# Banded attention with queries and keys projected transposed, scores on 64x64 tiles and the mix by token; and the gating of the first attention in two multiplies

### Which function is being tuned?

```python
x = x + _L0_attn_ref(_layernorm(x), ...)      # gated, 16 heads, recurrent state of 64 slots
x = x + _L0_ffn_ref(_layernorm(x), ...)       # fp8-rounded linear
x = x + _L1_attn_ref(_layernorm(x), ...)      # banded attention, below
x = x + _L1_ffn_ref(_layernorm(x), ...)       # 64 experts, top 4, and two shared ones

# end of the first attention (o: output of a head, g = x @ Wg)
o = o * jax.lax.rsqrt(jnp.mean(jnp.square(o), axis=-1, keepdims=True) + EPS) * g_norm_weight
o = o * (g * jax.nn.sigmoid(g))
return o.reshape(b, t, VALUE_DIM) @ Wo

# banded attention: N_HEADS = 16, HEAD_DIM = 128, WINDOW = 64
qkv = jnp.einsum('bnd,ed->bne', x, w_qkv)
q, k, v = jnp.split(qkv, 3, axis=-1)          # then to heads
q, k = _rope(q, k, offset=0)                  # x * cos + rotate_half(x) * sin
valid = (j > i - WINDOW) & (j <= i)
scores = jnp.einsum('bhnd,bhkd->bhnk', q, k) * scale
scores = jnp.where(valid[None, None], scores, -jnp.inf)
att = jax.nn.softmax(scores, axis=-1)
out = jnp.einsum('bhnk,bhkd->bhnd', att, v)
y = jnp.einsum('bni,di->bnd', out, w_o)
```

### Which lines change?

In the banded attention the weights of q and k are rearranged on the host into units of 2 x 128 columns: a unit holds q or k of a pair of heads, with the first halves of both heads in one block of 128 and the second halves in the other. A unit is projected with the weights stationary and 512 tokens streaming, so q and k come out with features on partitions and are never turned. The rotation multiplies each block by cos and sin (four 128x512 multiplies on VectorE), and GpSimd subtracts and adds. One unit is projected in each step, five steps ahead of the step that uses it. The scores are products of 64 rows (half a head), 64 queries and 128 keys, 16 in a step, each on a quarter of the array. The mix has the probabilities stationary and gives the output by token; VectorE divides it by the sum of the exponentials, and TensorE turns it (4 turns). All steps are written out, without loops. In the first attention the four multiplies by norm factor and gate become one by the gate, placed ahead of the clip of the next tile, and one by the norm factor.

```diff
--- before.py
+++ after.py
@@ -614,16 +614,20 @@
                     dve.wait_ge(c["y_add"], done(G))
                     measure_tile(nc, X, stats, tile)
 
+            def o_gate(G, b):
+
+                dve.wait_ge(c["p_o"], done(G))
+                dve.wait_ge(c["gate_out"], done(G))
+                nc.vector.tensor_tensor(pairs(c3(o[:, b, :])), ps_os, pairs(c3(gate[:, b, :])), ALU.mult)\
+                    .then_inc(c["og_out"], 1)
+
             def o_norm(G, b):
 
+                dve.wait_ge(c["og_out"], done(G))
                 dve.wait_ge(c["ms_pow"], done(G))
-                dve.wait_ge(c["gate_out"], done(G))
-                for h in range(GH):
-                    v = slice(h * DV, (h + 1) * DV)
-                    last = nc.vector.scalar_tensor_tensor(o[:, b, v], ps_o(h), ms[:, b, 2, h:h + 1],
-                                                          gate[:, b, v], ALU.mult, ALU.mult)
-                last.then_inc(c["o_out"], 1)
-
+                nc.vector.tensor_tensor(c3(o[:, b, :]), c3(o[:, b, :]),
+                                        ms[:, b, 2, :].unsqueeze(2).broadcast_to([P, GH, DV]), ALU.mult)\
+                    .then_inc(c["o_out"], 1)
 
             def wo_high(g):
                 if g:
@@ -649,6 +653,8 @@
                 nc.vector.tensor_tensor(pairs(attn_m[:, b, :, :]), ps_as,
                                         tri.unsqueeze(1).unsqueeze(1).broadcast_to([P, 2, 2, P]),
                                         ALU.mult).then_inc(c["at_out"], 1)
+                if prev:
+                    o_gate(H - 1, n)
                 if nxt:
                     clip(H + 1)
                 if prev:
...
+        KC = WIN + SPAN
+        VR = 3
+        wv_hi, wv_lo = sb("wv_hi", [P, 2, KD, GW], F32R), sb("wv_lo", [P, 2, KD, GW], F32R)
+        wo_hi, wo_lo = sb("wo_hi", [P, 2, GH, D], F32R), sb("wo_lo", [P, 2, GH, D], F32R)
+        Q = sb("Q", [P, 2, 2, 2, SPAN])
+        K = sb("K", [P, 2, 2, 2, KC])
+        rope = sb("rope", [P, 2, 2, SPAN])
+        V = sb("V", [P, VR, GW])
+        Vs = sb("Vs", [P, VR, GW])
+        sc = sb("sc", [P, 2, 2, SEEN])
+        nmax = sb("nmax", [P, GH])
+        prob = sb("prob", [P, 2, GH, SEEN])
+        den = sb("den", [P, 2, 2, GH])
         pT = sb("pT", [P, GH, P])
+        o = sb("o", [P, GH, DH])
         oT_hi, oT_lo = sb("oT_hi", [P, GH, P], F32R), sb("oT_lo", [P, GH, P], F32R)
 
+        ps_u = bank("ps_u", [P, 2, SPAN])
+        ps_v = bank("ps_v", [P, GW])
+        ps_s = bank("ps_s", [P, 2, 512])
+        ps_t = bank("ps_t", [P, 512])
+        ps_m = bank("ps_m", [P, 512])
         ps_y = bank("ps_y", [P, 512])
 
...
-                    last = nc.tensor.transpose(bank_[:, h * P:(h + 1) * P], rot[:, i, h, :], ident)
...
+            def unit(U, c):
+                u, g = U % UNITS, U // STEPS
+                if c == 0:
+                    pe.wait_ge(w_low[u], g + 1)
+                if U:
+                    pe.wait_ge(u_read, 2 * U - 1 + c)
+                cols = slice(u * UW + c * P, u * UW + (c + 1) * P)
                 for k in range(KD):
+                    for i, (w, x) in enumerate(passes((w_hi, w_lo), (xh, xl))):
+                        last = nc.tensor.matmul(ps_u[:, c, :], w[:, k, cols], x[:, k, tokens(U)],
                                                 start=(k == 0 and i == 0), stop=(k == KD - 1 and i == 2))
+                last.then_inc(p_u, 1)
+
+            def project_v(n):
+                g = n // STEPS
+                pe.wait_ge(v_low, g + 1)
+                after(pe, v_out, n - 1)
+                for k in range(KD):
+                    for i, (x, w) in enumerate(passes((xh, xl), (wv_hi, wv_lo))):
+                        last = nc.tensor.matmul(ps_v[:], x[:, k, tile(n) * P:(tile(n) + 1) * P], w[:, g % 2, k, :],
+                                                start=(k == 0 and i == 0), stop=(k == KD - 1 and i == 2))
+                last.then_inc(p_v, 1)
+
+            def scores(n):
+                s, j = n // 4 % 2, n % 4
+                pe.wait_ge(rot, n // 4 * UNITS + UNITS)
+                after(pe, masked, n - 1)
+                for pair in range(2):
+                    for c in range(2):
+                        for e in range(2):
+                            for a in range(2):
+                                r = slice(a * WIN, (a + 1) * WIN)
+                                q0, k0 = j * P + e * WIN, j * P + e * WIN
+                                last = nc.tensor.matmul(ps_s[e * WIN:(e + 1) * WIN, a, pair * SEEN:(pair + 1) * SEEN],
+                                                        Q[r, s, pair, c, q0:q0 + WIN], K[r, s, pair, c, k0:k0 + SEEN],
+                                                        start=(c == 0), stop=(c == 1), skip_group_check=True)
+                last.then_inc(p_s, 1)
+
+            def turn_prob(n):
+                pe.wait_ge(exp_out, n + 1)
                 for h in range(GH):
+                    last = nc.tensor.transpose(ps_t[:, h * P:(h + 1) * P], prob[:, n % 2, h, :], ident)
+                last.then_inc(p_pt, 1)
+
+            def mix(n):
+                pe.wait_ge(pt_out, n + 1)
+                pe.wait_ge(v_out, n + 1)
+                pe.wait_ge(vprev, n + 1)
+                after(pe, on_out, n - 1)
                 for h in range(GH):
+                    for e, v in enumerate((Vs, V)):
+                        q = slice(e * WIN, (e + 1) * WIN)
+                        last = nc.tensor.matmul(ps_m[q, h * DH:(h + 1) * DH], pT[:, h, q],
+                                                v[:, n % VR, h * DH:(h + 1) * DH], start=True, stop=True)
+                last.then_inc(p_m, 1)
+
+            def turn_o(n):
+                pe.wait_ge(on_out, n + 1)
                 for h in range(GH):
+                    last = nc.tensor.transpose(ps_t[:, h * P:(h + 1) * P], o[:, h, :], ident)
+                last.then_inc(p_ot, 1)
+
+            def out_project(n):
+                g = n // STEPS
+                after(pe, y_add, n - 1)
+                pe.wait_ge(o_lo, n + 1)
+                pe.wait_ge(wo_low, g + 1)
                 for h in range(GH):
                     for i, (x, w) in enumerate(passes((oT_hi, oT_lo), (wo_hi, wo_lo))):
+                        last = nc.tensor.matmul(ps_y[:, 0:D], x[:, h, :], w[:, g % 2, h, :],
                                                 start=(h == 0 and i == 0), stop=(h == GH - 1 and i == 2))
+                last.then_inc(p_y, 1)
+
+            for U in range(AHEAD):
+                for c in range(2):
+                    unit(U, c)
+            project_v(0)
+            for n in range(N + 1):
+                if n:
+                    turn_prob(n - 1)
+                if n < N:
+                    scores(n)
+                if n + 1 < N:
+                    project_v(n + 1)
+                if n:
+                    mix(n - 1)
+                if n + AHEAD < N:
+                    unit(n + AHEAD, 0)
+                if n:
+                    turn_o(n - 1)
+                if n + AHEAD < N:
+                    unit(n + AHEAD, 1)
+                if n:
+                    out_project(n - 1)
 
...
+            def rotate(U, c):
+                at = slice(U // UNITS % 2 * SPAN, (U // UNITS % 2 + 1) * SPAN)
+                dve.wait_ge(p_u, 2 * U + c + 1)
+                if c == 0:
+                    after(dve, rot, U - 1)
+                nc.vector.tensor_tensor(rope[:, c, 0, :], ps_u[:, c, :], cos[:, at], ALU.mult)
+                nc.vector.tensor_tensor(rope[:, c, 1, :], ps_u[:, c, :], sin[:, at], ALU.mult).then_inc(u_read, 1)
+
+            def mask_max(n):
+                dve.wait_ge(p_s, n + 1)
+                after(dve, exp_out, n - 1)
                 nc.vector.scalar_tensor_tensor(
+                    sc[:].rearrange("p a j x -> p a (j x)"), ps_s[:, :, 0:2 * SEEN], DH ** -0.5,
+                    mask[:, 0 if first(n) else 1, :].unsqueeze(1).broadcast_to([P, 2, 2 * SEEN]),
+                    ALU.mult, ALU.add).then_inc(masked, 1)
+                dve.wait_ge(masked, n + 1)
+                nc.vector.tensor_reduce(nmax[:], sc[:].rearrange("p a j x -> p (a j) x"), AX, ALU.max, negate=True).then_inc(maxed, 1)
+
+            def v_before(n):
+                after(dve, v_out, n - 1)
+                after(dve, p_m, n - VR)
+                nc.vector.tensor_copy(Vs[0:WIN, n % VR, :], V[P - WIN:P, (n - 1) % VR, :]).then_inc(vprev, 1)
+
+            def inverse(n):
+                dve.wait_ge(exp_out, n + 1)
+                nc.vector.reciprocal(den[:, n % 2, 1, :], den[:, n % 2, 0, :]).then_inc(inv_out, 1)
+
+            def o_norm(n):
+                dve.wait_ge(p_m, n + 1)
+                dve.wait_ge(inv_out, n + 1)
+                after(dve, p_ot, n - 1)
+                nc.vector.tensor_tensor(o[:], c3(ps_m[:]), den[:, n % 2, 1, :].unsqueeze(2).broadcast_to([P, GH, DH]),
+                                        ALU.mult).then_inc(on_out, 1)
+
+            def o_low(n):
```

(152 more changed lines are left out.)

314 lines of the change are left out of this document (74 added, 240 removed).

### What does the profiler show before the change?

How to read it: one execution, slowest core, us unless ns; L and a number is a source line. 1 busy time by engine, 2 the same in 40 slices (tenths; PEclk the granted TensorE clock), 3 DMA queues, 4 the chain that set the end, 5 groups by cost and what they waited for, 6 DMA issues and landing times. The chain is left out here.

```text
span 2054.1 us, 39738 instructions
## 1 busy us (share of the span) xinstructions
PE 1805.2 (88%) x13587; PEld 1556.3 (76%) x13587; DVE 1390.3 (68%) x2986; ACT 837.5 (41%) x2008; POOL 830.0 (40%) x1165
## 2 busy tenths in 40 slices
PE   5999999999999999982699999999999966839990
PEld 3888888888888888871488888888888845738880
DVE  5777777777777777768766666666777646615545
ACT  3444444444444444421355555555555541213330
POOL 3333433344333433324433444444444315737770
PEclk9999999999999999985799999999999967969995
DMA  2100010002950000000110010010000042277755
GB/s 91 47 0 0 0 48 0 0 0 78 308 3 0 1 1 0 0 0 8 68 38 0 1 42 0 0 42 0 0 1 0 0 164 82 93 186 207 206 167 220
DMA packets 72760, 108.20 MB, mean 53 GB/s; under 512 B 24988, under 2 KB 53980, under 8 KB 72028
## 3 DMA queue, kind: packets, MB, share of 16 engines
q1 hardware_dynamic: 62300, 77.38, 13.6%
q0 software_dynamic: 9216, 25.44, 3.5%
q10 hardware_dynamic: 1152, 4.19, 0.5%
HBM read 62.17 MB, written 45.09 MB: 52 GB/s over the span
## 5 line engine op out<-in xcount | busy, mean ns | idle before, releaser
L1391 POOL TENSOR_TENSOR b_rot<-b_by_cos,b_by_sin 128x512 f32<-128x512 f32 x128 | 164.8, 1288 | 363.4 <-DVE b_by_sin L1293 359.7
L788 POOL TENSOR_TENSOR a_ms<-a_ms,a_esq 128x4 f32<-128x4 f32 x64 | 14.3, 223 | 442.4 <-DVE a_ms L704 442.4
L1875 POOL DMA_INDIRECT ys<-m_yb,m_dest x128 | 122.8, 960 | 73.2 <-ACT m_yb L1974 43.0
L1251 ACT ACTIVATE b_prob<-b_sc,b_nmax 128x128 f32<-128x128 f32 x256 | 99.7, 391 | 52.5 <-DVE b_nmax L1335 52.5
L596 DVE RECIPROCAL a_rz<-a_ps_sz 128x256 f32<-128x256 f32 x64 | 112.5, 1757 | 3.2 <-PE a_ps_sz L344 3.2
L555 ACT ACTIVATE a_sq<-a_ps_og 128x512 f32<-128x512 f32 x64 | 38.2, 597 | 176.6 <-PE a_ps_og L450 161.2
L678 DVE TENSOR_TENSOR a_mix_m<-a_ps_av,square_consts 128x512 f32<-128x512 f32 x64 | 44.3, 692 | 94.0 <-PE a_ps_av L430 94.0
L1142 PE MATMUL b_ps_o<-b_pT,b_V 128*128 128x64 f32 x512 | 100.0, 277 | 0.0
L1142 PE MATMUL b_ps_o<-b_pT,b_Vs 128*128 128x64 f32 x512 | 96.5, 270 | 0.7 <-ACT b_pT L1224 0.7
L1305 DVE TENSOR_TENSOR b_oT_lo<-b_ps_o,b_oT_hi 128x512 fp32r<-128x512 f32 x64 | 44.3, 692 | 67.7 <-ACT b_oT_hi L1229 67.7
L1142 PEld LDWEIGHTS b_ps_o<-b_pT,b_Vs 128*128 128x128 f32 x512 | 83.3, 193 | 6.2 <-ACT b_pT L1224 1.1
(11 more groups left out here) (344 smaller groups left out, 6295.4 us busy)
## 6 DMA issues: line engine op xcount, KB each, us to landing
xs<-a_zeros SPq DMA_DIRECT2D x32, 528.0 KB, 14.7
m_xb<-xs SPq DMA_DIRECT2D x32, 528.0 KB
wgu_all<-wgu SPq DMA_DIRECT2D x4, 2048.0 KB, 15.1
m_wd<-wd SPq DMA_DIRECT2D x2, 2048.0 KB, 17.5
f_got<-ys SPq DMA_DIRECT2D x8, 512.0 KB, 15.3
f_got<-ys ACTq DMA_DIRECT2D x8, 512.0 KB, 15.2
X<-x SPq DMA_DIRECT2D x2, 1024.0 KB, 7.2
a_w_raw<-Wv SPq DMA_DIRECT2D x4, 512.0 KB, 5.9
```

What stands on the lines that cost most here:

```text
L1251: last = nc.scalar.activation(prob[:, b, h, :], sc[:, b, h, :], ACT.Exp, bias=nmax[:, b, h:h + 1], accum_out=den[:, b, 0, h:h + 1])
L1391: nc.gpsimd.tensor_tensor(rot[:, i, :, :], by_cos[:, i, :, :], by_sin[:, i, :, :], ALU.add)\
L1875: pool.indirect_dma_start(ys, bass.IndirectOffsetOnAxis(ap=dest[:, i % HOMES, j:j + 1], axis=0), yb[:, i % RING, j // 2, j % 2, :], None). ...
```

### What were the times without the change?

| what | value |
| --- | --- |
| time, median of 3 runs | 2058.79 us (2056.43 to 2060.56) |
| the profiled execution | 2055.9 us, span 2054.1 us |
| busy: PE, PEld, DVE, ACT, POOL | 88%, 76%, 68%, 41%, 40% |
| mean granted clock | 0.938 of full speed |
| L623, the four multiplies of the first attention | 71.4 us busy, 256 instructions |
| L1391, the addition of the rotation on GpSimd | 164.8 us busy, 128 instructions |
| L1142, the mix on TensorE | 100.0 + 96.5 us busy, 1024 instructions |

### What was predicted before the run?

Both changed stages were taken as bound by TensorE. 2058.8 + 23 (banded attention) - 15 (first attention) = 2067 us; as the late start may be partly hidden, 2064 us, range 2015 to 2092.

### Did it help?

The edit saved 1.7% of the run time.

The changed kernel took 2021.9 us (median; 2018.1 to 2023.5) against 2058.1 us of the kernel before: ratio 0.9825, 95% interval [0.9812, 0.9837], 36 us less. The forecast was 2064 us.

What follows compares the result with a forecast made beforehand.

Steps and rivals of the forecast that it cites:

- the cost of the scores: Banded attention step: scores double to 16 products of 64 rows; if each pair costs what it does now, +0.9 us.
- strongest rival: Banded attention: four 64x64 quarters run side by side, scores stay at 1.0 us, steps lose 0.9 us each: about 2010 us.
- the late output projection: Banded attention step: 1.4 us of VectorE rotation ahead of the output's low part starts the output projection about 0.5 us late.
- The mix and the turns: Banded attention step: mix as 8 products on column halves 1.02 us for 1.70, -0.7; eight turns removed, four added, -0.5.
- The sum of the step: Banded attention: TensorE's work falls 0.3 us, output projection starts 0.5 us late; +0.1 us a step, about +8 us in 64.
- The prologue: Banded attention, before first scores: four units rotated and combined through a single buffer, 26 us where about 10, so +16.
- the last steps without the projections of q and k: End of the banded attention: the last steps without projections give 3 us back.
- The first attention: First attention: four multiplies TensorE waits for (0.3 us a step) become two; 0.25 us a step gained, -15 us.
- The one multiply by the norm factor: First attention: the second of the two remaining multiplies is about 0.35 us shorter.

### Why was the prediction wrong?

The kernel got 36 us faster (2058.1 to 2021.9 us), and the forecast was 2064 us: no gain or a small loss. Most of it was made in the banded attention, where a step of TensorE fell from 9.89 to 9.37 us.

**The step that failed: the cost of the scores.** The forecast let the scores' 16 products of 64 rows cost twice the 8 products of 128 rows before, by carrying over the price of a pair: +0.9 us a step. In fact 32 instructions took 1.03 us where 16 had taken 1.02 (a product is two instructions). A product of 64 rows, 64 weight columns and 128 streamed columns uses a quarter of the array, and neighbours in different quarters run beside each other: in the trace the 32 instructions start in eight rounds of four, 0.109 us from round to round (0.16 behind the first), and the 16 before in eight rounds of two at the same pace. With the same products ordered so that only two quarters alternate, the scores took 1.52 us and the kernel 2053.6 us; with one quarter at a time, 2.49 us and 2111.2 us. So keeping all four quarters in turn is worth 89 us against one quarter at a time, the slowest order tried. 0.86 us over 63 steps is 54 us; with that term at 0.01 us the forecast's own sum would have been near 2013 us. The Trainium skill, "TensorEngine Tiling (Array Packing)", section "Key Properties", has it that different tiles can load weights and multiply in parallel. The three runs agree with it, with 1.03, 1.52 and 2.49 us. The forecast named this case as its strongest rival, at 2010 us, and gave it too little weight. The price that misled it was read from products on two column halves, two of which run at a time; it does not hold for four quarters.

**The main cause of the gain** is TensorE's own work in a step of the banded attention: 9.89 to 9.37 us, 33 us in 63 intervals. Three parts make it. The mix, with 64 weight columns on the two column halves, fell from 1.70 to 1.03 us; with the old form put back into the changed kernel the step took 9.93 us and the kernel 2062.0 us, 40 us more, so without the mix by token nothing would be left of the gain. Queries and keys are not turned and the output is: 0.79 to 0.36 us, by the two timelines; this was not tried by itself. The scores kept their time though they became twice as many. Against these stand 0.56 us more around the projections: the late output projection, and starts and waits beside it (below). That the steps are written out without loops brought nothing that the traces show: in the kernel before, steps inside its loops and at their ends took the same 9.89 us once the splits at the changes of group were left out.

**The mix and the turns** were forecast at -0.7 and -0.5 us a step and came at -0.67 and -0.43 us: right, the turns a little less than forecast. The sum of the step was a little low: its rounded terms, -0.3 us of work and +0.5 us of late start, make +0.2 us, or 13 us in 64 steps, and the forecast put +0.1 us and 8 us. It took a step to be some 9.75 us; a steady one is 9.89.

**The late output projection** was forecast at 0.5 us a step, and put down to the rotation that VectorE does ahead of the low part of the output. It came at 0.36 us (0.59 us behind the start of the last product, where 0.23 would do), and the cause held in part: with the low part made first, the late start fell by 0.14 us, the step from 9.37 to 9.24 us and the kernel to 2014.6 us. Even then the output projection started 0.22 us after the last product had passed, and 0.10 us after the low part had ended. What remains is the chain of turn, high part on ScalarE and low part on VectorE, 2.05 us from the start of the turn to the start of the output projection (2.19 us with the rotation ahead), against 1.82 us for the turn and the half unit of projection laid over it. Two more costs, 0.2 us a step together, were not in the forecast: 0.08 to 0.09 us stand ahead of the mix (the projection of v takes 1.59 us from start to start, and 1.51 with the old mix behind it), and 0.1 us at the starts of the projections, which now come in three pieces and not in two. With 0.36 us they make the 0.56.

**The changes of head group** were left out of the forecast, which took every step of the kernel before as an average one. Three of them took 13.87, 13.88 and 12.31 us; by the timeline VectorE split the next weights into high and low parts for 4.4 us between two steps. With all loads and splits behind the first group left out of the kernel before, it took 2047.1 us, ratio 0.9946 [0.9928, 0.9965], and the three long steps were gone. The changed kernel makes the low parts of q's and k's weights on GpSimd, ahead of their use, and has no long step there: some 11 us. The excess varies a little from run to run (another run with the same banded attention had 12.28 us at the first change).

**The prologue** was forecast at +16 us (four units rotated and combined through one buffer; 26 us where it was about 10) and measured at +16.2 us (29.2 where it was 13.0): the difference and its cause, 5.2 us a unit, held. It gives back nearly half of what the steady steps gain. For the last steps without the projections of q and k the forecast had 3 us back. The end behind the last scores was indeed 3.7 us shorter, but the last four intervals took 3.6 us more than four steady ones, so nothing came of it: with no such projection to cover them, TensorE's waits for the normalised output (0.80 us) and for the low part (1.63 us) stood open, and behind them the granted clock fell to half of full speed for part of each step (0.84 on average between 1590 and 1600 us).

**The first attention** was forecast at -15 us and gave about 5: with the change of the gate alone the kernel took 2052.0 us, ratio 0.9977 [0.9966, 0.9988]. The mechanism was right: TensorE's wait for the gated output fell, from 18.1 to 9.5 us in the window. The size was off twice. The one multiply by the norm factor was to be 0.35 us shorter than the four multiplies, which span 1.11 us; it is 0.17 us shorter, 942 ns on average, where the gate multiply of the same size takes 679 ns. It runs into GpSimd's addition of the running sum: in one step that ran from 313.56 to 314.28 us by the trace, and the multiply, started at 313.87, took 0.96 us. The Trainium skill, "SBUF — State Buffer", section "SBUF: two separate sides", says that VectorE with two SBUF inputs and a GpSimd operation that reads SBUF take a shared port pair in turn, each for its whole instruction. The multiply's durations, 679 ns at least, 959 in the middle and 1317 at most, agree in direction; a wait to the end of the addition and 0.68 us behind it would be 1.09 us, more than the 0.96 seen, and no run here took GpSimd's addition away, so that the encounter lengthens the multiply is likely and not shown. So a step fell by 0.16 us and not 0.25, and the three steps at the changes of group became 0.8 to 2.4 us longer (15.04 to 15.85, 17.38 and 17.44 us), which gave back 5 us. Why, the runs don't settle.

### What carries over to other kernels?

Count how many parts of the array a set of small products uses at once, not how many products there are: cutting each product in half along the contraction is free where the halves go to other quarters and follow one another in turn (32 instructions in 1.03 us where 16 took 1.02), and the loop order alone was worth 89 us here. When both forms of a product are at hand, prefer the one whose stationary side fits half the columns, and let the two column halves take turns (1.70 to 1.03 us). When a stage is forecast from one steady step, look at the longest steps too: weights split between two steps cost some 10 us that no steady step showed. And look at the first and last steps: work that covers waits in a steady step is missing there.

### What was not expected of the hardware?

The 32 instructions of the scores took 0.86 us with four quarters in turn, 1.35 us with two and 2.32 us with one (the score times less 0.17 us at the two ends of the group). So even one quarter at a time is 2.7 times as long and not four times. The starts in the traces show why. An instruction of one quarter follows the one before it in the same quarter after 0.109 us, in every order (the very first after 0.16). But around each change of quarter the last four of the old quarter and the first four of the new one run beside each other. With one quarter at a time that makes 4 lone starts, 12 pairs around the three changes and 4 lone starts: 20 rounds of 0.109 us, where the order with two quarters in turn has 12 rounds and that with four in turn has 8. The rows of the one-quarter order, scores alone (the count in brackets also has those still running from before the stretch):

```profile
1343.57:1344.00 0.43, 0.42 (x4) 1.00 0.00 0
1344.50:1345.00 0.50, 0.50 (x12) 1.00 0.05 16
1345.50:1346.00 0.50, 0.50 (x8) 1.00 0.00 0
```

In the first stretch 4 instructions start, in the middle one 8, in the last one 4. The trace does not name the quarter of an instruction; which of a pair belongs to which is read from the order of the program and the spacing of the starts.
